# Rests of three turns in one gathered tile, and the eighth h1 transpose from VectorE to TensorE

## What was changed

The rests of three turns (six halves) now share one tile. Its edges are listed by a step function that PE and DVE make from the search result; one small indirect DMA per three turns fetches their (source, destination) pairs. In the first layer one turn of three gathers, normalises and makes one-hots for this tile; in the second, three gathers per three turns bring its source rows, destination rows and edge attributes, and PE transposes them, so the selection by one-hot from h1 and its operands are gone. The messages of the rests are made once per three turns. DVE transposes seven of the eight h1 chunks of a turn; PE transposes the eighth and ACT copies it out. The order of some products and copies of a turn is changed accordingly.

```diff
-HALF_WINDOW = 320
-MAIN, REST = 256, 64
+MAIN = 256
+SHARE = 3
+GROUPS = -(-NB // SHARE)
...
-               .then_inc(pair_in[t % PAIR_SLOTS], 16)
-            eng.dma_start(PW[REST * h:REST * (h + 1), t, 4, :], pairs[bass.ds(at + MAIN, REST), :])\
                .then_inc(pair_in[t % PAIR_SLOTS], 16)
 
...
+                dve.wait_ge(steps_made, 2)
+                nc.vector.tensor_tensor(step[:, :, :], ps[1][:, 512:512 + W].rearrange("p (g j) -> p g j", g=GROUPS),
+                                        K[:, C_STEP:C_COLS].rearrange("p (g j) -> p g j", g=GROUPS), ALU.add)\
+                  .then_inc(edge_link, 1)
+                dve.wait_ge(edge_link, 1)
+                nc.vector.scalar_tensor_tensor(out=step[:, :, :], in0=at_slot, scalar=pidx, in1=step[:, :, :],
+                                               op0=ALU.is_le, op1=ALU.mult).then_inc(edge_link, 1)
+                dve.wait_ge(edge_link, 2)
+                nc.vector.tensor_reduce(edge[:, :], step[:, :, :], AX.X, ALU.add).then_inc(edge_link, 1)
+                dve.wait_ge(edge_link, 3)
+                nc.vector.tensor_scalar(rest_i[:, :], edge[:, :], pidx, None, ALU.add)
...
                 def fetch_src(t):
-                    for c in range(TILES):
+                    if t % SHARE == 0:
+                        fetch_rest(t // SHARE)
+                    for c in range(4):
                         nc.gpsimd.indirect_dma_start(
                             out=YG[:, t % E_SLOTS, c, :], out_offset=None, in_=h1_dram,
                             in_offset=bass.IndirectOffsetOnAxis(ap=PW[:, t, c, 0:1], axis=0))\
                             .then_inc(yg_in[t % E_SLOTS], 16)
 
+                def fetch_pairs(g):
+                    nc.gpsimd.indirect_dma_start(
+                        out=PR[:, g, :], out_offset=None, in_=pairs,
+                        in_offset=bass.IndirectOffsetOnAxis(ap=rest_i[:, g:g + 1], axis=0)).then_inc(pr_in, 16)
+
+                def fetch_rest(g):
+                    if g >= 2:
+                        pool.wait_ge(sel_made, SHARE * (g - 2) + 1)
+                    for k, (table, at) in enumerate(((h1_dram, PR[:, g, 0:1]), (h1_dram, PR[:, g, 1:2]),
+                                                     (eas, rest_i[:, g:g + 1]))):
+                        nc.gpsimd.indirect_dma_start(
+                            out=YR[:, g % 2, k, :], out_offset=None, in_=table,
+                            in_offset=bass.IndirectOffsetOnAxis(ap=at, axis=0)).then_inc(yr_in[g % 2], 16)
+
+                fetch_pairs(0)
                 for t in range(NB):
...
+                    for c in range(4):
...
+                    g = t // SHARE
+                    if t % SHARE == 0:
+                        pool.wait_ge(pr_in, 16 * (g + 1))
+                        nc.gpsimd.indirect_dma_start(
+                            out=XG[:, t % G_SLOTS, 4, :], out_offset=None, in_=x,
+                            in_offset=bass.IndirectOffsetOnAxis(ap=PR[:, g, 0:1], axis=0))\
+                            .then_inc(g_in[t % G_SLOTS], 16)
+                        nc.gpsimd.tensor_scalar(rel_r[:, g:g + 1], PR[:, g, 2:3].bitcast(F32), float(t * SUPER), None,
+                                                ALU.subtract)
+                        if g + 1 < GROUPS:
+                            fetch_pairs(g + 1)
                     nc.gpsimd.tensor_scalar(rel[:, t, :], PW[:, t, :, 2].bitcast(F32), float(t * SUPER), None,
                                             ALU.subtract).then_inc(rel_ready, 1)
...
-                def onehot_t(t):
-                    dve.wait_ge(db_in[t % E_SLOTS], 32 * (t // E_SLOTS + 1))
-                    if t >= 2:
-                        dve.wait_ge(sel_made, t - 1)
-                    for h in range(2):
-                        last = nc.vector.tensor_scalar(OHT[:, t % 2, h * REST:(h + 1) * REST], DB[:, t % E_SLOTS, h, :],
-                                                       pidx, float(t * SUPER + (h + 1) * HALF - P), ALU.subtract,
-                                                       ALU.is_equal)
-                    last.then_inc(oht_ready, 1)
...
-                    for c in range(TILES):
+                    if t % SHARE == 0:
+                        g = t // SHARE
+                        nc.vector.tensor_scalar(rest_onehots(g), late_nodes, rel_r[:, g:g + 1], None, ALU.is_equal)
+                    for c in range(4):
...
-                    h1 = YD[:, t % Y_SLOTS, :, :]
-                    h1t = H1T[:, t % 2, :].rearrange("p (j n) -> p j n", j=CHUNKS)
+                    h1 = YD[:, t % Y_SLOTS, 0:BY_DVE, :]
+                    h1t = H1T[:, t % 2, 0:BY_DVE * P].rearrange("p (j n) -> p j n", j=BY_DVE)
...
+                        if i % SHARE == 0:
+                            act.wait_ge(rest_made, i // SHARE + 1)
+                            nc.scalar.activation(MSGT[:, 512:640], pw[:, bank6:bank6 + P], ACT.Relu,
+                                                 bias=c1_col).then_inc(rest_kept, 1)
...
-                        nc.scalar.copy(SELT[:, :], pw[:, bank4:bank4 + 640]).then_inc(sel_kept, 1)
+                        many = 7 * P if t % SHARE == 0 else 4 * P
+                        nc.scalar.copy(SELT[:, 0:many], pw[:, bank4:bank4 + many]).then_inc(sel_kept, 1)
+                        if t >= 2:
+                            act.wait_ge(w2a_made, t - 1)
+                        nc.scalar.copy(H1T[:, t % 2, BY_DVE * P:], ps[0][:, 512:512 + P]).then_inc(h1t_tail, 1)
...
-                        nc.scalar.copy(M2[:, 0:512], pw[:, bank7:bank7 + 512])
-                        nc.scalar.copy(M2[:, 512:640], ps[0][:, 0:P]).then_inc(m2_kept, 1)
+                        last = nc.scalar.copy(M2[:, 0:512], pw[:, bank7:bank7 + 512])
+                        if i % SHARE == 0:
+                            last = nc.scalar.copy(M2[:, 512:640], ps[0][:, 0:P])
+                        last.then_inc(m2_kept, 1)
...
-                        nc.scalar.copy(SRCT[:, :], pw[:, bank6 - 128:bank6 + 512]).then_inc(src_kept, 1)
+                        nc.scalar.copy(SRCT[:, :], pw[:, bank6:bank6 + 512]).then_inc(src_kept, 1)
...
-                spare, z = ps[0], ps[1]
+                spare, turned, z = ps[0][:, 0:P], ps[0][:, 512:512 + P], ps[1]
...
-                def select(t, j):
-                    h1, last = YD[:, t % Y_SLOTS, j, :], None
-                    if j % 2 == 1:
-                        c = j // 2
-                        if c == 0:
-                            pe.wait_ge(ys_in[t % D_SLOTS], 64 * (t // D_SLOTS + 1))
+                def select(t):
+                    pe.wait_ge(yd_in[t % Y_SLOTS], 16 * (t // Y_SLOTS + 1))
+                    if t >= 1:
+                        pe.wait_ge(h1t_tail, t)
+                    nc.tensor.matmul(turned, YD[:, t % Y_SLOTS, BY_DVE, :], ident, is_transpose=True, start=True,
+                                     stop=True, skip_group_check=True)
+                    pe.wait_ge(ys_in[t % D_SLOTS], 64 * (t // D_SLOTS + 1))
+                    for c in range(4):
                         last = nc.tensor.matmul(sel[:, c * P:(c + 1) * P], YS[:, t % D_SLOTS, c, :], ident,
                                                 is_transpose=True, start=True, stop=True, skip_group_check=True)
-                    if j % HALF_CHUNKS == HALF_CHUNKS - 1:
-                        h = j // HALF_CHUNKS
-                        last = nc.tensor.matmul(tail[:, h * REST:(h + 1) * REST], h1,
-                                                OHT[:, t % 2, h * REST:(h + 1) * REST], start=True, stop=True,
-                                                skip_group_check=True)
-                    return last
+                    g = t // SHARE
+                    if t % SHARE == 0:
+                        pe.wait_ge(yr_in[g % 2], 48 * (g // 2 + 1))
+                        for k in range(3):
+                            last = nc.tensor.matmul(tail[:, k * P:(k + 1) * P], YR[:, g % 2, k, :], ident,
+                                                    is_transpose=True, start=True, stop=True, skip_group_check=True)
+                    last.then_inc(sel_made, 1)
 
                 def from_h1(t):
                     pe.wait_ge(h1t_made, t + 1)
+                    pe.wait_ge(h1t_tail, t + 1)
                     if t >= 1:
...
                         ea = EA[:, t % E_SLOTS, :, :]
-                        message(0, srcs[:, 0:P], w1[2], ea[:, :, MAIN:])
-                        message(1, srcs[:, 0:P], w1[0], SELT[:, 512:640])
-                        message(2, srcs[:, 0:P], w1[1], SRCT[:, 0:P]).then_inc(rest_made, 1)
+                        if t % SHARE == 0:
+                            for k, w in enumerate((w1[1], w1[0], w1[2])):
+                                last = message(k, srcs[:, 0:P], w, SELT[:, (4 + k) * P:(5 + k) * P])
+                            last.then_inc(rest_made, 1)
                         if t >= 1:
```

(156 more changed lines are left out.)

46 lines of the change are left out of this document (18 added, 28 removed).

## What the kernel has to compute

```python
h = relu(layernorm(x))                              # layer 0
x = x + ((1 + eps) * h + segment_sum(h[src], dst)) @ W + b
h = relu(layernorm(x))                              # layer 1; u is one row for all nodes
msg = relu(concat(h[dst], h[src], edge_attr, u) @ W1.T + b1)
x = x + relu(concat(h, segment_sum(msg, dst), u) @ W2.T + b2)
```

## The kernel as it stood

| | before |
|---|---|
| time, median of 3 (range) | 955.73 us (955.54 to 957.74) |
| the profiled execution: time, span | 954.71 us, 952.9 us |
| PE busy | 874.9 us (92%) |
| PE weight load busy | 604.7 us (63%) |
| DVE busy | 877.6 us (92%) |
| ACT busy | 586.6 us (62%) |
| GpSimd busy | 685.4 us (72%) |
| DMA | 221.81 MB, mean 233 GB/s |
| chain that ended last | DVE 35%, PE 30%, ACT 21%, issue 6% |

### Profiler output for the unedited kernel

How to read it: one execution, slowest core, us unless ns; L and a number is a source line. 1 busy time by engine, 2 the same in 40 slices (tenths; PEclk the granted TensorE clock), 3 DMA queues, 4 the chain that set the end, 5 groups by cost and what they waited for, 6 DMA issues and landing times.

```text
span 952.9 us, 16852 instructions
## 1 busy us (share of the span) xinstructions
PE 874.9 (92%) x4469; PEld 604.7 (63%) x4469; DVE 877.6 (92%) x2437; ACT 586.6 (62%) x1328; POOL 685.4 (72%) x743
## 2 busy tenths in 40 slices
PE   0599999999999999975999999999999999999996
PEld 0366666666666666643666666667667667667664
DVE  3699999999999999947899999999999999999994
ACT  0489999999999999981344344344344344344342
POOL 2777777777777777777777777777777777777720
PEclk9999999999999999997999999999999999999999
DMA  3569999999999999766788888888888888888864
GB/s 103 122 196 247 251 251 250 252 254 251 273 259 277 259 251 258 249 205 197 176 250 243 236 252 244 239 251 245 240 249 236 245 239 251 245 240 250 245 177 150
DMA packets 259744, 221.81 MB, mean 233 GB/s; under 512 B 66220, under 2 KB 229488, under 8 KB 259648
## 3 DMA queue, kind: packets, MB, share of 16 engines
q1 hardware_dynamic: 236464, 175.10, 62.1%
q0 software_dynamic: 22144, 45.40, 19.3%
q10 hardware_dynamic: 1040, 0.22, 0.1%
HBM read 143.56 MB, written 77.07 MB: 232 GB/s over the span
## 4 chain that ended last, share of the span: by engine, by line
DVE 35%; PE 30%; ACT 21%; issue 6%; DMA 2%; POOL 2%; SPq 1%; POOLq 0%; ACTq 0%; DVEq 0%
DVE H1T L604 15%; PE pw L774 9%; ACT H L642 8%; ACT H L630 7%; DVE ST L496 7%; PE ps L784 7%; PE ps L769 5%; DVE OH L545 3%; ACT X1T L669 3%; DVE XR L610 3%; PE pw L830 3%; DVE OH L592 2%; DVE HE L535 2%; POOL XG L462 2%; ACT RT L652 1%
## 5 line engine op out<-in xcount | busy, mean ns | idle before, releaser
L604 DVE STREAM_TRANSPOSE H1T<-YD 32x256 f32<-32x256 f32 x784 | 341.5, 436 | 10.1
L462 POOL DMA_INDIRECT XG<-in_x_dram,pair_windows x245 | 237.5, 969 | 89.9 <-issue 79.7
L452 POOL DMA_INDIRECT YG<-h_scratch,pair_windows x245 | 238.0, 971 | 74.7 <-issue 73.2
L445 POOL DMA_INDIRECT YS<-h_scratch,pair_windows x196 | 192.9, 984 | 55.2 <-issue 54.8
L630 ACT ACTIVATE H<-XD,NMR,RX 128x128 f32<-128x128 f32 x392 | 163.6, 516 | 2.9 <-DVE NMR L525 2.9
L679 ACT ACTIVATE H<-ps,c_cols 128x1024 f32<-128x1024 f32 x49 | 54.6, 1115 | 160.3 <-PE ps L789 160.3
L642 ACT ACTIVATE H<-pw,NMR,RX 128x128 f32<-128x128 f32 x392 | 142.3, 469 | 2.2 <-DVE NMR L525 1.3
L725 PE MATMUL ps<-OH,HE 128*128 128x368 f32 (+1 forms) x392 | 125.6, 464 | 0.0
L784 PE MATMUL ps<-OH,HE 128*128 128x368 f32 (+1 forms) x392 | 124.1, 459 | 0.7 <-ACT HE L694 0.7
L738 PE MATMUL ps<-RT,w0s 128*128 128x512 f32 x196 | 97.6, 619 | 20.2 <-ACT RT L652 19.8
L784 PEld LDWEIGHTS ps<-OH,HE 128*128 128x128 f32 x392 | 74.4, 190 | 56.4 <-issue 23.0
(11 more groups left out here) (87 smaller groups left out, 1379.9 us busy)
## 6 DMA issues: line engine op xcount, KB each, us to landing
XD<-in_x_dram SPq DMA_DIRECT2D x49, 512.0 KB, 5.6
x1t_scratch<-X1T SPq DMA_DIRECT2D x49, 512.0 KB
h_scratch<-H SPq DMA_DIRECT2D x49, 512.0 KB
YD<-h_scratch SPq DMA_DIRECT2D x49, 512.0 KB, 5.5
XR<-x1t_scratch SPq DMA_DIRECT2D x49, 512.0 KB, 5.1
out_dram<-XR SPq DMA_DIRECT2D x49, 512.0 KB, 2.8
EA<-in_eaT_dram SPq DMA_DIRECT2D x98, 160.0 KB, 3.9
XG<-in_x_dram,pair_windows POOLq DMA_INDIRECT x245
```

The costliest lines, as they stand in the source:

```text
L445: nc.gpsimd.indirect_dma_start(out=YS[:, t % D_SLOTS, c, :], out_offset=None, in_=h1_dram[0:min(t + 2, NB) * SUPER, :], in_offset=bass.Ind ...
L452: nc.gpsimd.indirect_dma_start(out=YG[:, t % E_SLOTS, c, :], out_offset=None, in_=h1_dram, in_offset=bass.IndirectOffsetOnAxis(ap=PW[:, t, ...
L462: nc.gpsimd.indirect_dma_start(out=XG[:, t % G_SLOTS, c, :], out_offset=None, in_=x, in_offset=bass.IndirectOffsetOnAxis(ap=PW[:, t, c, 0: ...
L604: last = nc.vector.transpose(h1t[f:f + BLOCK, :, n:n + BLOCK], h1[n:n + BLOCK, :, f:f + BLOCK])
```

## A guess before measuring

PE bounds the second layer before, GpSimd's gathers after: last gather near 918 us, 2 us landing and about 22 us behind it give a 942 us span, plus 2.8 us to the median: 944.5 us, 8 in 10 between 935 and 953.

## Timing with the edit

New time over old: 0.9892, so faster.

The changed kernel took 947.48 us (median of 7, 942.91 to 950.89), the kernel before 957.74 us in the 7 runs beside it (955.54 to 959.58). The ratio is 0.9892, 95% interval 0.9877 to 0.9906: about 10 us faster. The profiled execution after took 947.76 us, its span is 945.9 us, 7.0 us less than before.

What follows compares the result with a forecast made beforehand.

Steps and rivals of the forecast that it cites:

- PE sets the second layer before, and GpSimd only keeps up: Second layer, kernel before: a turn repeats after 10.23 us of PE work alone; GpSimd's 157 gathers per 200 us leave no room.
- By PE alone the layer would lose 39 us and end near 918 us: Second layer: PE's turn falls by 0.82 us to 9.4; over 48 turns 39 us, if gathers allowed it.
- the longer opening: Opening: the step search and one more gather ahead of the first turn add some 2 us.
- GpSimd's gathers take over, because their number doesn't fall: Second layer, changed kernel: 379 gathers from the first source gather on, against 377 before, keep the 39 us from being gained.
- The last gather near 918 us: Second layer's end: last gather, at 912.78 us before, comes 2.5 us later by count plus some 2 us of opening.
- the first layer is filled by ACT, whose work doesn't change: First layer: ACT fills it at 7.8 us a turn, and its work stays the same.
- Each gather costs 1.27 us with its gaps: Second layer, GpSimd: 157 gathers issued in 200 us, 1.27 us each including gaps.
- The other side that the prediction named: Second layer: gathers of shared rests slow GpSimd to 1.33 us each, PE waits, 962 us; slower outcomes overall got chance 0.05.
- 24 us from the issue of the last gather to the end, 2 for its landing and 22 behind it: Kernel's end: gather lands 2 us later, then PE, ACT, DVE and last store need about 22 us; span 942 us.
- step from span to median: Whole kernel: 2.8 us stand between the span and the median timed value, taking 942 to 944.5 us.
- DVE's shorter transposes are of no account, as DVE isn't the limit: Second layer: DVE loses 0.42 us and up to an eighth of 7 us of transposes, about 9.2 us a turn.

## Afterwards

### Why the prediction was right, and where its terms were off

The forecast was 944.5 us in a range of 935 to 953, by this path: PE sets the second layer before; the change takes 0.82 us a turn from it; GpSimd's gathers, two more than before, then set it. The measured 947.48 us came by that path. That it came within 3 us of the forecast is in part luck: three terms were off by 5 to 7 us and mostly cancelled.

- *PE sets the second layer before, and GpSimd only keeps up*: right. With 33 gathers of the kernel before left out, the ratio is 0.9998 (0.9985 to 1.0012).
- *By PE alone the layer would lose 39 us and end near 918 us*: right. With the same 33 gathers left out of the changed kernel its span is 914.4 us and its time 916.32, with PE busy all the time. (39 us less than the span of 952.9 is 914; 918 fits the time, 955.7 less 39, with the 2 us of the longer opening.) A turn there takes 9.43 us where 9.4 was forecast; 31 of the 38 us that the span could lose are hidden behind the gathers in the changed kernel.
- *GpSimd's gathers take over, because their number doesn't fall*: right, and the main cause of the measured outcome. 156 gathers fill 200 us after as 157 did before; the chain that ended last is now 34% GpSimd, and leaving out 33 gathers made the changed kernel 31 us faster (947.48 to 916.32, one run), the kernel before not at all. Three turns have twelve source gathers and three for the shared rests, where they had fifteen, and 17 groups of three turns make 379 of the whole where 49 turns made 377.
- *The last gather near 918 us*: it was issued at 916.72, but two terms were off and cancelled: the run of gathers began 6.9 us earlier than assumed and took 6.3 us more. The opening did grow, by 1.6 us (the first normalisation on ACT starts at 34.48 instead of 32.91 us). The step that failed was "the first layer is filled by ACT, whose work doesn't change": ACT had no idle time there before or after, but the turn fell from 7.82 to 7.68 us, and the run of gathers began 4.9 us earlier instead of 2 us later. DVE was in the first layer's chain of waits before (from 100 to 390 us 14.8% for the row statistics and 7.4% for the one-hots) and wasn't after. But with two thirds of the time of a turn's removed operations put back on DVE the turn was 7.72 us and the run began only 0.1 us later, so DVE explains a quarter of the shorter turn; the cause of the rest stays open, with GpSimd's fewer gathers there as an untested rival.
- *Each gather costs 1.27 us with its gaps*: mis-sized; it was 1.29. The run of gathers took 8.8 us more, of which two gathers are 2.5; some 5 us are gathers that were held up by DVE's last operation of a turn, the sum that writes the output (128x1024, 1.21 us). While PE paced everything, that operation met the same gather at the same moment of nearly every turn, and cost it mostly 0.17 us. Once GpSimd and DVE ran at their own lengths, the meetings moved, and one cost up to 0.91 us, and once 1.21 us. With an operation of 0.75 us in its place, which leaves x1 out of the output, the kernel took 937.60 us. The other side that the prediction named, 1.33 us a gather because those of the shared rests are slower, didn't come: they show 1.00 us busy on average, the source gathers 0.99.
- *24 us from the issue of the last gather to the end, 2 for its landing and 22 behind it*: mis-sized; it was 29.2. The last gather's rows reach PE at 919.62 us, 2.9 us after it was issued, and 26.3 us remain to 945.9. PE had waited 2.06 us for these rows. The granted clock is 0.84 from 920 to 930 us, so part of that stretch ran at 1.2 of 2.4 GHz, where it was 1.00 in the kernel before; eight 128-wide products there took 1.71 us instead of 1.06. These 5.2 us more, less 1.3 us for the earlier last gather and 1.2 us for a smaller step from span to median (1.6 instead of 2.8 us), are 2.7 of the 3.0 us by which the measured time is above the forecast.
- *DVE's shorter transposes are of no account, as DVE isn't the limit*: the prediction gave them no gain of their own, and that left out more than half of the outcome. With all eight transposes on DVE and the shared rests kept, the kernel took 953.25 us, ratio 0.9968 against 0.9892. DVE's length isn't the limit there (it still waits 21.1 us for PE). The run of gathers took 6.2 us longer, and the excess of its gathers was 6.2 us larger: 16 gathers instead of 5 were held for 0.85 us or more by DVE's last operation of a turn. That the longer transposes bring this operation to worse moments is read from these counts; no run moved the operation alone. With the operation of 0.75 us in its place seven and eight transposes differed by 2.8 us instead of 5.8.

The Trainium skill, page "SBUF — State Buffer", section "SBUF: two separate sides", says that DVE and GpSimd share one pair of ports as an exclusive lock for a whole instruction, and that a DMA issued from GpSimd can't get its descriptors written while DVE runs an operation in a two-port mode. Its section "Who interferes with whom" counts TENSOR_SCALAR among the operations that can run in such a mode, and this case's traces agree: the one-input TENSOR_SCALAR (0.75 us for 1024 elements) held gathers, to 0.80 to 0.82 us after its end. Of operations with two SBUF inputs that section says that they contend with a GpSimd operation that reads SBUF, and that a TENSOR_TENSOR did not stall a DMA. Here the two-input TENSOR_TENSOR did hold indirect gathers, 25 of them in the changed kernel and by up to 1.21 us, and the measurement decides.

### What to carry to other kernels

When a change lightens one saturated engine, look for the engine that comes next by counting its instructions times their spacing, issue gap included, and not by its busy share: here an engine at 72% was full. Then ask which of its instructions another engine can hold up, since a cost of 0.17 us that is locked to one moment of the turn became 0.91 us in some turns when the engines' turns drifted apart. Before spreading work for its length, look at the operation that holds the other engine: making it shorter, in a kernel whose output then lacks x1, was worth 9.9 us, about as much as the whole change. Moving it was not tried.

### What the hardware showed that I hadn't expected

- An indirect gather issued by GpSimd that began 0.18 to 0.92 us into DVE's 128x1024 TENSOR_TENSOR (1.21 us, two inputs in SBUF) ended 0.82 us after it, wherever in it it began. Those that began in its last 0.02 us took the usual 0.945 us. Of those that began shortly ahead of it in the changed kernel, 20 at 0.08 to 0.11 us lost at most 0.07 us, and one at 0.12 us lost 1.21. It held 43 of the 377 gathers of the second layer before and 25 of the 379 after, not counting that one.
- A 128x1024 TENSOR_SCALAR from SBUF to SBUF took 0.75 us where the TENSOR_TENSOR took 1.21, and held gathers that began in it to 0.80 to 0.82 us after its end; others that had begun 0.4 us ahead of it ended 0.12 us after it. The transposes (L678) held none: 252 gathers that began during them took 0.945 us on average.
- PE's granted clock fell to 0.84 in the 10 us after its waits at the end of the changed kernel (920 to 930 us), and was 1.00 in the same stretch of the kernel before.
